# A two-layer graph network: two of 56 gathered tiles of a turn come from an on-chip table instead

## What was changed

In slots 3 and 5 of each turn the eighth tile is no longer gathered. The table (x in layer 0, A in layer 1) is held on the chip turned: 64 partitions, one column a node. For each of the tile's 128 edges VectorE copies one column of the table, at an address that it loads into a register, into `turned`; PE then turns `turned` back by a matmul with the identity that accumulates onto the summand in PSUM, and VectorE copies that tile from PSUM to `gat`. A tile's 128 copies are made in two halves at two steps of the turn, 16 addresses at a time. The byte offsets (4 times `src`) are made at the start of the kernel, stored to DRAM and loaded back into one row. After each batch of layer 0 PE also makes A turned, and VectorE stores it. The tables of sums share their buffers with the turned tables and the offsets; they are cleared by VectorE and ScalarE instead of by DMA, and `dst` comes in an order in which its load is contiguous.

```diff
+PICKED = {3: (0, 1), 5: (2, 3)}
+SLOTS = {u: i for i, u in enumerate(PICKED)}
+PICKS = len(PICKED)
+CHUNK = 16
+HALF_TILE = P // 2
...
-        sum0 = sb("sum0", [D, COLS])
-        sum1 = sb("sum1", [D + 1, COLS])
+        nodes0 = sb("nodes0", [P, COLS])
+        sum0 = nodes0[0:D]
+        tables = (nodes0[D:2 * D], nodes0[0:D])
+        nodes1 = sb("nodes1", [P, COLS])
+        sum1 = nodes1[0:D + 1]
+        pick_off = nodes1[WIN:WIN + 1, :].bitcast(U16)
...
+        turned = sb("turned", [D, PICKS, P])
...
+        def tiles_gathered(u):
+            return TILES - 1 if u in PICKED else TILES
...
-                        gather_group(table, turn_no(pool, k, t), u, TILES)
+                        gather_group(table, turn_no(pool, k, t), u, tiles_gathered(u))
...
-            act.dma_start(sum0.ap().rearrange("p (r c) -> p r c", c=ZERO_COLS),
-                          zeros[0:D, :].unsqueeze(1).to_broadcast([D, COLS // ZERO_COLS, ZERO_COLS])
-                          ).then_inc(sums_cleared, 16)
-            act.dma_start(dst_i[:], dst_v).then_inc(dst_in, 16)
+            act.dma_start(dst_i[:], dst_cols_in).then_inc(dst_in, 16)
...
+            act.dma_start(tables[0][:, 0:N_PAD], xT_in_dram).then_inc(xT_in, 16)
+            act.wait_ge(pick_bytes_made, 1)
+            act.dma_start(pick_dram, pick_bytes[:]).then_inc(pick_bytes_out, 16)
+            act.wait_ge(pick_bytes_out, 16)
+            act.dma_start(pick_off[:, 0:PICKS * TURNS * P], pick_dram.rearrange("r e -> (r e)").unsqueeze(0)
+                          ).then_inc(pick_off_in, 16)
...
+            for c in range(0, COLS, ZERO_COLS):
+                ins = act.activation(sum1[:, c:c + ZERO_COLS], zeros[0:D + 1, :], ACT.Copy)
+            ins.then_inc(sums_cleared, 1)
...
+                gathered_cols = tiles_gathered(u) * D
+                mm = pe.matmul(z_ps[u % 2][:, 0:gathered_cols], ident[:], attr[:, u, 0:gathered_cols],
+                               start=True, stop=True)
+                if u in PICKED:
+                    pe.matmul(z_ps[u % 2][:, gathered_cols:], ident[:], attr[:, u, gathered_cols:],
+                              start=True, stop=False)
+                else:
+                    mm.then_inc(attr_up[u], 1)
+
+            def lift_picked(m, u, lifted):
+
+                pe.wait_ge(picked[u], m)
+                pe.matmul(z_ps[u % 2][:, (TILES - 1) * D:TILES * D], turned[:, SLOTS[u], :], ident[0:D, 0:D],
+                          start=False, stop=True).then_inc(lifted[u], 1)
...
                     segment_sums(m, u, D)
+                    if u + 1 in PICKED:
+                        lift_picked(m, u + 1, attr_up)
...
+                for first, end in ((0, BANK_ROWS), (BANK_ROWS, BLK)):
+                    mm = pe.matmul(wide_ps[1][0:D, first * P:end * P], W1AB[:, 0:D], x1T[:, first:end, :],
+                                   start=True, stop=True)
+                mm.then_inc(AT_done, 1)
...
+            def pick_half(table, t, u, half):
+
+                for chunk in range(half * HALF_TILE, (half + 1) * HALF_TILE, CHUNK):
+                    places = [dve.alloc_register(f"place_{table.offset}_{u}_{chunk + e}") for e in range(CHUNK)]
+                    dve.load(places, pick_off[:, bass.ds(t * P + (SLOTS[u] * TURNS * P + chunk), CHUNK)])
+                    cols = [table.bitcast(U8)[:, bass.ds(dve.snap(place, donate=True, min_val=0, max_val=4 * (N - 1),
+                                                                  out_of_modulus=4), 4)].bitcast(F32)
+                            for place in places]
+                    for col in cols:
+                        dve.lower_ap(col)
+                    for e, col in enumerate(cols):
+                        ins = dve.tensor_copy(turned[:, SLOTS[u], chunk + e:chunk + e + 1], col)
+                if half:
+                    ins.then_inc(picked[u], 1)
+
+            def pick_tiles(table, t, step):
+                for u, steps in PICKED.items():
+                    for half, at in enumerate(steps):
+                        if at == step:
+                            pick_half(table, t, u, half)
+
+            def add_up(u):
+                gathered_cols = tiles_gathered(u) * D
+                ins = dve.tensor_tensor(gat[:, u, 0:gathered_cols], z_ps[u % 2][:, 0:gathered_cols],
+                                        gat[:, u, 0:gathered_cols], ALU.add)
+                if u in PICKED:
+                    ins = dve.tensor_copy(gat[:, u, gathered_cols:], z_ps[u % 2][:, gathered_cols:])
+                ins.then_inc(added[u], 1)
+
             def turn0(k, t, m, own):
                 make_hot(t, m, 0)
                 for u in range(RING):
                     dve.wait_ge(gathered[u], m * (16 * TILES))
                     dve.wait_ge(attr_up[u], m)
-                    dve.tensor_tensor(gat[:, u, :], z_ps[u % 2][:], gat[:, u, :], ALU.add).then_inc(added[u], 1)
+                    add_up(u)
+                    pick_tiles(tables[0], t, u)
                     if u + 1 < RING:
                         make_hot(t, m, u + 1)
...
+                dve.wait_ge(AT_done, s + 1)
+                carry_wait(dve)
+                dve.tensor_copy(cols_v(tables[1], s), wide_ps[1][0:D, 0:BATCH].rearrange("k (c p) -> k c p", p=P))
...
-            dve.wait_ge(sums_cleared, 32)
+            dve.wait_ge(xT_in, 16)
+            dve.wait_ge(pick_off_in, 16)
             each_turn(dve, 0, n_pass, turn0, batch0, lambda k: move_window(0, k))
```

More of the change, by code:

```diff
@@ L25 @@
 I32 = mybir.dt.int32
+U8 = mybir.dt.uint8
+U16 = mybir.dt.uint16
 ALU = mybir.AluOpType
@@ L52 @@
 STEPS = 5
+PICKED = {3: (0, 1), 5: (2, 3)}
[3 more added lines that the diff above has]
+HALF_TILE = P // 2
+assert all(v < u for u, steps in PICKED.items() for v in steps) and PICKS * TURNS <= P
+assert 2 * COLS >= PICKS * TURNS * P and HALF_TILE % CHUNK == 0
 assert HALF <= P and N < N_PAD and COLS % ZERO_COLS == 0 and TURNS < 2 ** STEPS and BATCHES <= WIN
@@ L59, in last_user, with build @@
     return (u - 2, m + 1) if u >= 2 else (RING - 1 - (RING - 1 - u) % 2, m)
-def build(nc, x, src, dst, dst_row, ea, ew, W, b, eps, W1, b1, W2, b2, out):
+def build(nc, x, xT_in_dram, src, src_row, dst, dst_cols_in, dst_row, ea, ew, W, b, eps, W1, b1, W2, b2, out):
     ctx = ExitStack()
@@ L79, in build @@
         B_dram = nc.dram_tensor("B_dram", (COLS, D), F32).ap()
+        pick_dram = nc.dram_tensor("pick_dram", (PICKS * TURNS, P), U16).ap()
         x1_dram = nc.dram_tensor("x1_dram", (N_PAD, D), F32).ap()
@@ L115, in build @@
         final_i = sb("final_i", [P, TURNS + 1], I32)
-        sum0 = sb("sum0", [D, COLS])
-        sum1 = sb("sum1", [D + 1, COLS])
+        nodes0 = sb("nodes0", [P, COLS])
[4 more added lines that the diff above has]
+        pick_off = nodes1[WIN:WIN + 1, :].bitcast(U16)
+        pick_src = sb("pick_src", [PICKS * TURNS, P], I32)
+        pick_bytes = sb("pick_bytes", [PICKS * TURNS, P], U16)
+        turned = sb("turned", [D, PICKS, P])
         idx = sb("idx", [P, RING, TILES], I32)
@@ L160, in build @@
         rows_in = sem("rows_in")
+        xT_in = sem("xT_in")
+        pick_src_in = sem("pick_src_in")
+        pick_bytes_made = sem("pick_bytes_made")
+        pick_bytes_out = sem("pick_bytes_out")
+        pick_off_in = sem("pick_off_in")
         dst_in = sem("dst_in")
@@ L189, in build @@
         B_spread = ring_sem("B_spread")
+        picked = ring_sem("picked")
         res_in = sem("res_in")
@@ L207, in build @@
         AB_high_copied = sem("AB_high_copied")
-        dst_v = dst.rearrange("(g p j) -> p g j", p=P, j=TILES)
+        AT_done = sem("AT_done")
         def edges(t, u):
@@ L367, in gather_pass @@
                     for u in range(RING):
-                        gather_group(table, turn_no(pool, k, t), u, TILES)
+                        gather_group(table, turn_no(pool, k, t), u, tiles_gathered(u))
                 m = turn_no(pool, k, TURNS - 1)
                 for u in range(RING - 1):
-                    gather_group(table, m, u, TILES)
+                    gather_group(table, m, u, tiles_gathered(u))
                 gather_group(table, m, RING - 1, LAST_TILES)
@@ L391, in _ @@
             act.dma_start(dst_rows, dst.rearrange("(h p e) -> p h e", h=2, p=HALF)).then_inc(rows_in, 16)
-            act.wait_ge(zeros_made, 1)
-            act.dma_start(sum0.ap().rearrange("p (r c) -> p r c", c=ZERO_COLS),
-                          zeros[0:D, :].unsqueeze(1).to_broadcast([D, COLS // ZERO_COLS, ZERO_COLS])
-                          ).then_inc(sums_cleared, 16)
-            act.dma_start(dst_i[:], dst_v).then_inc(dst_in, 16)
+            act.dma_start(dst_i[:], dst_cols_in).then_inc(dst_in, 16)
+            for u, i in SLOTS.items():
+                act.dma_start(pick_src[i * TURNS:(i + 1) * TURNS, :],
+                              src_row.rearrange("o (t u j p) -> (o t) u j p", u=RING, j=TILES, p=P)[:, u, TILES - 1, :]
+                              ).then_inc(pick_src_in, 16)
```

(26 more changed lines are left out.)

## What the kernel has to compute

```python
def _L0_gnn_ref(x, edge_index, edge_attr, W, b, eps):
    src, dst = edge_index
    msg = jax.nn.relu(x[src] + edge_attr)
    agg = jax.ops.segment_sum(msg, dst, num_segments=x.shape[0])
    return jax.nn.relu(((1.0 + eps) * x + agg) @ W.T + b)

def _L1_gnn_ref(h, e, src, dst, W1, b1, W2, b2):
    x = jnp.concatenate([h[src], h[dst], e], axis=1)
    m = jax.nn.relu(x @ W1 + b1) @ W2 + b2
    return jax.ops.segment_sum(m, dst, num_segments=h.shape[0])

x = _layernorm(x + _L0_gnn_ref(x, edge_index, edge_attr_64, W, b, eps))
x = _layernorm(x + _L1_gnn_ref(x, edge_weight1, src, dst, W1, b1, W2, b2))
```

## Baseline

| | us |
|---|---|
| time, median of 3 runs | 3986.37 (3983.66 to 3986.41) |
| span of the profiled execution (its own time 3986.2) | 3986.2 |
| POOL (GpSimd) busy | 2952.1 (74%), 3134 instructions |
| PE busy | 2041.6 (51%) |
| DVE (VectorE) busy | 887.8 (22%), 1904 instructions |
| ACT (ScalarE) busy | 818.3 (21%) |
| chain that ended last | POOL 62%, issue 22%, PE 5%, DMA 3%, DVE 2%, ACT 2% |

### One profiled run, no edit

How to read it: one execution, slowest core, us unless ns; L and a number is a source line. 1 busy time by engine, 2 the same in 40 slices (tenths; PEclk the granted TensorE clock), 3 DMA queues, 4 the chain that set the end, 5 groups by cost and what they waited for, 6 DMA issues and landing times.

```text
span 3986.2 us, 40689 instructions
## 1 busy us (share of the span) xinstructions
PE 2041.6 (51%) x10593; PEld 1713.1 (43%) x10594; DVE 887.8 (22%) x1904; ACT 818.3 (21%) x925; POOL 2952.1 (74%) x3134
## 2 busy tenths in 40 slices
PE   2544444444444444445455555654655555565565
PEld 1323333333333333333355555654545555465454
DVE  2212122122212221222212121222122122212222
ACT  0101011011101110111133232332323333322232
POOL 6777777777777777777577777777777777777775
PEclk9666666666666666566555566565655655655565
DMA  8222222222222222222132222222322322222232
GB/s 139 66 53 62 53 62 62 55 60 62 59 56 62 62 62 53 62 57 67 30 82 69 69 73 69 73 69 69 78 69 69 78 71 72 69 73 73 63 79 55
DMA packets 269079, 265.99 MB, mean 67 GB/s; under 512 B 161939, under 2 KB 172691, under 8 KB 269067
## 3 DMA queue, kind: packets, MB, share of 16 engines
q0 software_dynamic: 100032, 102.63, 13.3%
q1 hardware_dynamic: 128968, 135.74, 12.0%
q10 hardware_dynamic: 40067, 27.49, 2.9%
HBM read 246.21 MB, written 12.87 MB: 65 GB/s over the span
## 4 chain that ended last, share of the span: by engine, by line
POOL 62%; issue 22%; PE 5%; DMA 3%; DVE 2%; ACT 2%; ACTq 2%; DVEq 1%; POOLq 1%; SPq 0%
POOL gat L360 62%; PE z_ps L562 2%; PE sum_ps L501 1%; PE z_ps L508 1%; DMA idx<-in_src 1%; ACTq L397 1%; DMA gat<-A_dram,idx 1%; DMA sum<-zeros 1%; DVE hT L758 1%; ACT L454 1%; ACT attr L454 0%; ACT attr L457 0%; DVE x_b L689 0%; DVE stats L676 0%; POOLq L264 0%
## 5 line engine op out<-in xcount | busy, mean ns | idle before, releaser
L360 POOL DMA_INDIRECT gat<-A_dram,idx x1563 | 1474.8, 944 | 524.0 <-issue 500.9
L360 POOL DMA_INDIRECT gat<-in_x,idx x1563 | 1476.3, 945 | 488.2 <-issue 475.7
L501 PE MATMUL sum_ps<-hot,msg 128*64 128x96 f32 (+1 forms) x6272 | 1009.8, 347 | 1470.0 <-ACT msg L417 1469.9
L501 PEld LDWEIGHTS sum_ps<-hot,msg 128*64 128x64 f32 (+1 forms) x6272 | 908.2, 211 | 1696.3 <-ACT msg L417 1671.4
L417 ACT ACTIVATE msg<-gat 128x512 f32<-128x512 f32 x392 | 244.9, 628 | 2290.4 <-DVE gat L699 1251.3
L562 PE MATMUL z_ps<-B_win,attr 97*128 97x64 f32 x3136 | 581.4, 366 | 197.0 <-ACT attr L457 196.3
L562 PEld LDWEIGHTS z_ps<-B_win,attr 97*128 97x128 f32 x3136 | 568.9, 281 | 211.9 <-issue 187.6
L742 DVE TENSOR_TENSOR gat<-z_ps,gat 128x512 f32<-128x512 f32 x196 | 135.6, 692 | 1246.3 <-DMA gat<-A_dram,idx 1084.8
L647 DVE TENSOR_TENSOR hot<-dst_rel,wide_ps 128x768 f32<-128x768 f32 x392 | 368.8, 947 | 101.8 <-issue 75.8
L699 DVE TENSOR_TENSOR gat<-z_ps,gat 128x512 f32<-128x512 f32 x196 | 135.6, 692 | 1136.9 <-DMA gat<-in_x,idx 1093.6
L517 PE MATMUL z_ps<-attr,ident 128*128 128x512 f32 x392 | 312.0, 904 | 30.4 <-issue 30.3
(11 more groups left out here) (67 smaller groups left out, 424.9 us busy)
## 6 DMA issues: line engine op xcount, KB each, us to landing
attr<-in_dst_row SPq DMA_DIRECT2D x196, 384.0 KB, 3.4
attr<-in_ea SPq DMA_DIRECT2D x196, 256.0 KB, 2.6
gat<-in_x,idx POOLq DMA_INDIRECT x1563
gat<-A_dram,idx POOLq DMA_INDIRECT x1563
idx<-in_src SPq DMA_DIRECT2D x392, 4.0 KB
B_win<-B_dram SPq DMA_DIRECT2D x196, 24.0 KB, 1.7
sum<-zeros ACTq DMA_DIRECT2D x1, 3209.4 KB
sum<-zeros ACTq DMA_DIRECT2D x1, 3160.0 KB
```

Of the source, the lines that this page charges most:

```text
L360: pool.indirect_dma_start(out=gat[:, u, j * D:(j + 1) * D], out_offset=None, in_=table[:, :], in_offset=bass.IndirectOffsetOnAxis(ap=idx[: ...
L501: mm = pe.matmul(sum_ps[u % 2][0:rows, 0:WIN], msg[:, u, j, 0:rows], hot[:, u, j, :], start=(j == 0), stop=(j == TILES - 1))
```

## On the chip

New time over old: 1.511, so slower.

The changed kernel takes 6020.85 us (median of 4 runs, 6015.17 to 6028.4) where the kernel before takes 3985.97 us in the same comparison. The ratio is 1.511, with a 95% interval of 1.508 to 1.513. The forecast was 3860 us, range 3843 to 4090.

A forecast was written before the change was run, and what follows sets the result against it. GpSimd's gathers were taken to bound the kernel: 3986 us less 141 for removed gathers, plus 5 for start and table turning, gave 3850; 10 more for held-up gathers gave 3860 us, range 3843 to 4090.

The forecast's parts named there:

- the price of register work: On VectorE, loading and adding a column's address: estimated 60 to 100 ns, making 140 to 180 ns a column in all.
- The forecast's named way to slower: VectorE becomes the bound if an address costs over 110 ns; 240 ns a column gives some 4,480 us; slower overall 0.34.
- the rest: VectorE's turn apart from the column copies and their addresses: 16 us busy plus near 2 us of issue.
- The gathers removed: On GpSimd, 112 of 3126 gathers go, at 1.257 us each, saving 141 us.
- 82 ns forecast: On VectorE, tiny operations such as the column copies follow one another at 82 ns.
- the extra matmuls: PE's small added matmuls fit, since PE waits too.
- The 5 us put down for the new start and for turning the table between the layers: Added to the end's path: an estimated 2 us for turning the table between layers, perhaps 3 us for the start-up.
- The allowance for gathers held up by VectorE's copies: 10 us added for GpSimd gathers held up by VectorE's stream, taking 3850 to 3860 us.
- Six further buffers absorb an uneven turn: VectorE's added work fits closely in a turn, and six further buffers absorb unevenness; no separate time given.

## Review

### Why the prediction was wrong

**The main cause.** The kernel became 51% slower because VectorE reads the column addresses into registers, 16 at a load, and such a load holds its sequencer (the part that hands out its instructions) for 3.59 us: 896 loads are 3,218 us. Sixteen columns take 4.57 us, 285 ns a column; 1.10 us of that is the copies. VectorE, not GpSimd, sets the pace. This is shown by two runs that differ only in the load's length: with 16 offsets loaded and one of them used the kernel took 5737 us, with one loaded and used it took 3844 us. With eight loaded, each used twice, it took 4344 us. (In these three runs an address serves several copies, so edges of a tile from the table get another edge's column; the number of copies stays.)

**The step that failed** is the price of register work: loading and adding a column's address was put at 60 to 100 ns, and was 217 ns, (4.57 - 1.10) / 16. Nine tenths of that is the load, not arithmetic: 0.29 us for one register and 0.220 us for each further one, against 0.28 us for all address instructions of 16 columns. The prediction said that no row priced it. A row for one register was there to be read: in the trace of the kernel before, VectorE's loads of a single register take 305 ns. Busy times leave such instructions out, and only the view of a source line lists them. That row would not have told what 16 cost, but if each cost 305 ns, a turn's 256 would be 78 us, more than GpSimd's 68, and if a load of 16 cost 305 ns in all, only 5 us: the forecast hung on a price that lay anywhere between.

The Trainium skill ("Runtime: NRT & Kernel Launch", section "Instruction fetch mechanics") gives about 200 ns a register for register loads, even in bulk; it speaks of those that the runtime makes from HBM. The loads here read from SBUF and come close: 220 ns for each further register. By the skill's figure 256 loads are an estimated 51 us a turn, as against the 57 us of the trace.

**The forecast's named way to slower** was this one: loading and adding an address costs over 110 ns, and at 240 ns a column the time is near 4,480 us. The mechanism was right; its time was too small. At the measured 285 ns a column the 256 take 73 us a turn. The kernel's turn, with its ends spread over the turns, is 6021 / 56 = 107.5 us, so the rest is 34 us where the forecast had 18 us. Part of that difference is waiting that the forecast left out: VectorE waits for PE's matmuls, 181 us in all for turned tiles, which is new, and 161 us for sums and 104 us for spread rows, which were 235 and 162 us before and lay behind GpSimd; and for PE in the batches.

**What was right.** The gathers removed were forecast to be worth 141 us; with the loads cut to one register the kernel was 142.6 us faster than before, and GpSimd's gathers with the idle time ahead of them were 143.5 us shorter. Copies at 69 ns each, against 82 ns forecast, and the extra matmuls stayed hidden there. The 5 us put down for the new start and for turning the table between the layers did not show: the two figures differ by 0.9 us.

**The allowance for gathers held up by VectorE's copies,** 10 us, was not needed: a gather takes 945 and 943 ns after (layer 0 and layer 1), 945 and 944 ns before. The Trainium skill ("SBUF — State Buffer", section "SBUF: two separate sides") says that a float32 copy within SBUF can lock GpSimd out while it writes descriptors. These copies of one element a partition, 14,336 of them, did not lengthen the gathers.

**"Six further buffers absorb an uneven turn"** failed in layer 1. With only one tile a turn taken from the table, in slot 3 and with its copies in two blocks of over 18 us, the kernel took 4177 us; with the same work in four shorter blocks, and in slot 5, it took 3987 us. In layer 1 the loads of indices stand in one ordered queue behind loads of `dst` rows, which have only two buffers and wait for PE, and those set GpSimd's lead: with the two blocks the queue waited 1,585 us at those rows, with the four 1,393 us, before the change 1,354 us. Whether the shorter blocks or the later slot saved the time is not shown. Even so cut, one tile saved nothing, and what still holds layer 1 there is open.

### What to carry to other kernels

Before an engine is given work whose addresses come from memory, price the register load itself: look up the sequencer's own loads by source line, since busy times hide them, and count registers, not load instructions. Then set the sum per turn against the time in which the present bound does its turn; a plan that is within its budget only on an unpriced term is a coin toss. And a lead of n buffers is only as long as the shallowest wait in the ordered queue that feeds them.

### What the runs showed of the hardware

A load of 1, 8 and 16 registers from SBUF by VectorE's sequencer took 0.290, 1.830 and 3.592 us, and between the copies of two loads of 16 VectorE stands idle for 3.46 us, or for 3.17 us where only one of the 16 addresses is worked out. The load of one register hardly showed: with it the idle time ahead of 14,336 copies was 26 us in all, so it runs while earlier copies are still running. Copies of one column of 64 partitions, at a column from a register, follow one another every 69 ns.
